# Memory layer: order of TensorE's slot, and where the sine products of the rotation are made

**Profiler page.** The page is one execution under the profiler, slowest core; times in us unless marked ns, Lnnn a source line. Parts: engine busy times, 40 slices in busy tenths (PEclk is TensorE's granted clock), DMA queues, the critical chain, the costliest instruction groups (busy, mean ns, idle before and its releaser), DMA issues. The chain is left out here.

```text
span 3033.3 us, 81234 instructions
## 1 busy us (share of the span) xinstructions
PE 2420.3 (80%) x31568; PEld 1718.7 (57%) x31568; DVE 1778.3 (59%) x5682; ACT 1421.4 (47%) x3528; POOL 810.0 (27%) x808
## 2 busy tenths in 40 slices
PE   2459975679943899999899996958888988888777
PEld 1238973459941244444344445946666666666677
DVE  4463336653343765565655533349888888888633
ACT  1236653246641254444444453635544544444354
POOL 0006651016650000000000001734433434443245
PEclk8559997759975798898888885979999999999878
DMA  3001120011136010111111000121111111111112
GB/s 114 0 28 44 49 83 11 0 38 48 48 104 198 20 50 17 39 32 33 27 28 32 17 1 35 48 78 51 45 42 45 45 42 45 45 45 45 47 32 88
DMA packets 81517, 139.79 MB, mean 46 GB/s; under 512 B 18484, under 2 KB 37597, under 8 KB 78718
## 3 DMA queue, kind: packets, MB, share of 16 engines
q1 hardware_dynamic: 67326, 106.35, 11.1%
q0 software_dynamic: 13824, 28.34, 3.2%
HBM read 69.69 MB, written 35.18 MB: 35 GB/s over the span
## 5 line engine op out<-in xcount | busy, mean ns | idle before, releaser
L1211 ACT ACTIVATE ca_pt<-ca_ps 128x512 f32<-128x512 f32 (+3 forms) x768 | 353.5, 491 | 422.1 <-PE ca_ps L1298 279.5
L568 PE MATMUL ffn_ps<-ffn_xst,ffn_up_w 128*128 128x128 f32 x3456 | 430.0, 279 | 0.2 <-issue 0.2
L568 PEld LDWEIGHTS ffn_ps<-ffn_xst,ffn_up_w 128*128 128x128 f32 x3456 | 411.9, 195 | 1.2 <-issue 1.2
L682 DVE TENSOR_TENSOR ffn_hid<-ffn_sg,ffn_ps 128x512 f32<-128x512 f32 x216 | 148.5, 687 | 362.6 <-PE ffn_ps L568 361.3
L1410 DVE TENSOR_REDUCE ca_m_far<-ca_ps 128x1 f32<-128x128 f32 (+5 forms) x384 | 238.8, 622 | 165.1 <-PE ca_ps L1274 161.2
L409 POOL MEMSET ffn_later<- 128x128 f32 x4 | 0.8, 206 | 1239.0 <-POOLq L42 1239.0
L1274 PE MATMUL ca_ps<-ca_stacks 72*128 72x512 bf16 (+3 forms) x768 | 235.7, 375 | 57.6 <-DMA ca_stacks<-scratch_piece 36.5
L440 POOL DMA_INDIRECT ffn_xs<-ffn_x,ffn_token_at x216 | 209.6, 970 | 253.8 <-DVE ffn_token_at L665 189.1
L1606 POOL TENSOR_TENSOR im_pt_e<-im_pt,im_own 128x512 f32<-128x512 f32 x128 | 162.5, 1269 | 430.3 <-DVE im_pt L1864 430.3
L1294 PE MATMUL ca_ps<-ca_stacks 75*128 75x512 bf16 (+3 forms) x768 | 261.8, 360 | 6.5 <-ACT ca_pt L1211 3.6
L445 POOL DMA_INDIRECT ffn_y<-ffn_ys,ffn_result_at x216 | 210.8, 976 | 154.6 <-DVE ffn_ys L688 147.6
(11 more groups left out here) (313 smaller groups left out, 4683.1 us busy)
## 6 DMA issues: line engine op xcount, KB each, us to landing
im_mates<-im_t SPq DMA_DIRECT2D x256, 128.0 KB, 2.4
ca_stacks<-scratch_piece SPq DMA_DIRECT2D x96, 192.0 KB
ffn_got<-ffn_y SPq DMA_DIRECT2D x48, 256.0 KB, 5.7
ffn_x<-ffn_xn SPq DMA_DIRECT2D x32, 256.0 KB, 2.0
scratch_piece<-ca_piece SPq DMA_DIRECT2D x24, 256.0 KB, 2.9
w_w<-in_L_ffn_experts_w_dram SPq DMA_DIRECT2D x2, 2048.0 KB, 12.1
scratch_toeplitz<-scratch_bias SPq DMA_DIRECT2D x2, 2048.0 KB, 14.2
ffn_xs<-ffn_x,ffn_token_at POOLq DMA_INDIRECT x216, 2.5
```

Source lines behind the costliest of these rows:

```text
L568: last = nc.tensor.matmul(ps[:, bank, j * P:j * P + P], up_w[:, n % WS, first + j * P:first + j * P + P], xst[:, n % 2, :], start=True, st ...
L1211: nc.scalar.activation(pt[:, i % 8, lo - c0:hi - c0], ps[:, tile_bank(i), lo - c0:hi - c0], ACT.Exp, scale=SCALE).then_inc(p_ready, 1)
```

**Timings so far.**

| what | before |
|---|---|
| time, median of 3 runs | 3032.69 us (3019.01 to 3058.39) |
| profiled execution, own time / span | 3034.97 us / 3033.3 us |
| busy over the span: PE, DVE, ACT, POOL | 2420.3, 1778.3, 1421.4, 810.0 us |
| granted TensorE clock, mean over the span | 0.846 |
| one line of the memory layer's slots (L1882, x128): first and last start | 2044.0 and 2846.1 us |
| busy in 2300 to 2400 us: PE, DVE, ACT, POOL | 87.04, 86.67, 50.12, 39.93 us |
| POOL in 2000 to 2800 us, waiting for the mates' DMA | 66.0 us in 55 waits |

**Computes.**

```python
def rope(t, pos):                      # pairs of neighbouring features are turned
    t2 = t.reshape(t.shape[:-1] + (d // 2, 2))
    rot = jnp.stack((-t2[..., 1], t2[..., 0]), axis=-1).reshape(t.shape)
    return t * cos + rot * sin

def step(carry, inp):
    mem, z = carry
    q_s, k_s, v_s, qn_s, kn_s = inp    # rotated q, k; v; q and k without rotation
    scores = jnp.where(mask, jnp.einsum('bhnd,bhmd->bhnm', q_s, k_s) * SCALE, -jnp.inf)
    sdpa = jnp.einsum('bhnm,bhmd->bhnd', jax.nn.softmax(scores, axis=-1), v_s)
    sq = elu1(qn_s)
    mem_out = jnp.einsum('bhnk,bhkv->bhnv', sq, mem) / (jnp.einsum('bhnk,bhk->bhn', sq, z)[..., None] + 1e-06)
    out = beta * mem_out + (1.0 - beta) * sdpa
    sk = elu1(kn_s)
    prev_v = jnp.einsum('bhnk,bhkv->bhnv', sk, mem) / jnp.einsum('bhnk,bhk->bhn', sk, z)[..., None]
    mem = mem + jnp.einsum('bhnk,bhnv->bhkv', sk, v_s - prev_v)
    z = z + sk.sum(axis=2)
    return ((mem, z), out)

out = o @ w_out                        # o: outputs of all segments, side by side
```

**Patch.** The order of TensorE's work in a slot is changed to two parts: what reads the last slot's results (`score`, `weigh`, `prev`, `num`), then the rest (`learn`, `project`, `lift_values`, `lift_keys`, `product`). `remember` moves from the head of VectorE's slot into the middle of `recall`, for one slot earlier. `sines` goes from VectorE: ScalarE copies the projections to SBUF (`xs`), the DMAs move that copy to the partner rows, and GpSimd multiplies with the sine table and adds. `t2` has one buffer, `xs` two. The blocks of the last output tile are taken in four parts of two head pairs each, in slots N + 1 to N + 4. At the layer's start the gate's exponentials come after the input's normalisation on ScalarE and VectorE.

```diff
                 for k in range(N):
-                    sp.wait_ge(S["t2_ready"], k + 1)
+                    sp.wait_ge(S["xs_ready"], k + 1)
                     if k >= 2:
-                        sp.wait_ge(S["rope_ready"], k - 1)
+                        sp.wait_ge(S["t2_ready"], k - 1)
                     for odd in range(2):
-                        sp.dma_start(mates[1 - odd:P:2, k % 2, :], t2[odd:P:2, k % 2, :]).then_inc(mates_ready[k % 2], 16)
+                        sp.dma_start(mates[1 - odd:P:2, k % 2, :], xs[odd:P:2, k % 2, :]).then_inc(mates_ready[k % 2], 16)
...
                 def rotate(k):
+                    pool.wait_ge(mates_ready[k % 2], 32 * (k // 2 + 1))
+                    if k:
+                        pool.wait_ge(S["rope_ready"], k)
+                    seg = lambda ap: ap.rearrange("p (n t) -> p n t", t=SEG)
+                    nc.gpsimd.tensor_tensor(seg(t2[:]), seg(mates[:, k % 2, :]), bc(cs[:, 1, :], 4 * P // SEG), ALU.mult).then_inc(S["t2_ready"], 1)
                     if k >= 2:
                         pool.wait_ge(S["scored"], k - 1)
                     pool.wait_ge(S["ab_used"], k + 1)
-                    pool.wait_ge(mates_ready[k % 2], 32 * (k // 2 + 1))
-                    nc.gpsimd.tensor_tensor(rope_qk[:, k % 2].rearrange("p a b -> p (a b)"), t1[:], mates[:, k % 2, :], ALU.subtract).then_inc(S["rope_ready"], 1)
+                    pool.wait_ge(S["t2_ready"], k + 1)
+                    nc.gpsimd.tensor_tensor(rope_qk[:, k % 2].rearrange("p a b -> p (a b)"), t1[:], t2[:], ALU.add).then_inc(S["rope_ready"], 1)
...
                 def features(k):
                     act.wait_ge(S["proj_ready"], k + 1)
+                    if k >= 2:
+                        act.wait_ge(mates_ready[k % 2], 32 * (k // 2))
+                    nc.scalar.activation(xs[:, k % 2, :], b_qk, ACT.Copy).then_inc(S["xs_ready"], 1)
...
                     if 0 <= k - 2 < N:
                         prev(k - 2)
+                        num(k - 2)
+                    if 0 <= k - 3 < LEARNED:
+                        learn(k - 3)
+                    if k + 1 < N:
+                        project(k + 1)
                     if 0 <= k < N:
                         lift_values(k)
-                    if 0 <= k - 2 < N:
-                        num(k - 2)
-                    if k + 1 < N:
-                        project(k + 1)
-                    for i, n in products.get(k, ()):
-                        product(k, i, n)
-                    if 0 <= k - 3 < LEARNED:
-                        learn(k - 3)
-                    if 0 <= k < N:
                         lift_keys(k)
+                    for p, b in products.get(k, ()):
+                        product(k, p, b)
...
-                def sines(k):
+                def cosines(k):
                     dve.wait_ge(S["er_ready"], k + 1)
-                    if k >= 2:
-                        dve.wait_ge(mates_ready[k % 2], 32 * (k // 2))
-                    nc.vector.tensor_tensor(seg(t2[:, k % 2, :]), seg(b_qk), tab(1), ALU.mult).then_inc(S["t2_ready"], 1)
-
-                def cosines(k):
                     if k:
                         dve.wait_ge(S["rope_ready"], k)
...
                     nc.vector.tensor_reduce(nm[:], s1[:], AX_X, ALU.max, negate=True).then_inc(S["nm_ready"], 1)
+                    if 0 <= j - 1 < LEARNED:
+                        remember(j - 1)
                     dve.wait_ge(S["rd_ready"], j + 1)
...
                 for k in range(N + 5):
-                    if 0 <= k - 4 < LEARNED:
-                        remember(k - 4)
                     if k < N:
-                        sines(k)
+                        cosines(k)
                     if 0 <= k - 3 < N:
                         sums(k - 3)
-                    if k < N:
-                        cosines(k)
                     if 0 <= k - 3 < N:
                         shares(k - 3)
```

More of the change, by code:

```diff
@@ L1493, in memory_layer @@
         ee, rr = s.sb("ee", [P, 4 * P]), s.sb("rr", [P, 4 * P])
-        t1, t2, mates = s.sb("t1", [P, 4 * P]), s.sb("t2", [P, 2, 4 * P]), s.sb("mates", [P, 2, 4 * P])
+        t1, t2 = s.sb("t1", [P, 4 * P]), s.sb("t2", [P, 4 * P])
+        xs, mates = s.sb("xs", [P, 2, 4 * P]), s.sb("mates", [P, 2, 4 * P])
         rope_qk = s.sb("rope_qk", [P, 2, 2 * PB, P])
@@ L1513, in memory_layer @@
         b_out = ps[:, UP:UP + BATCH, OUT:OUT + P]
-        names = ("rows_loaded", "gate_loaded", "loaded", "made", "g_ready", "setup", "xn_ready", "turned", "xt_ready", "proj_ready", "t2_ready", "mates_even", "mates_odd",
+        names = ("rows_loaded", "gate_loaded", "loaded", "made", "g_ready", "setup", "xn_ready", "turned", "xt_ready", "proj_ready", "xs_ready", "t2_ready", "mates_even", "mates_odd",
                  "ab_used", "er_ready", "el_ready", "rope_ready", "lift_ready", "lifted", "scored", "recalled", "s1_ready", "rd_ready", "nm_ready",
@@ L1540, in values_of @@
             return lift[:, j % NQ, 0].rearrange("p (h d) -> p h d", h=QH)
[L1544 to L1556, removed]
+        parts = [(i, 4 * n, 4) for i in range(W // 4 - 1) for n in range(2)] + [(W // 4 - 1, PB * q, PB) for q in range(NQ)]
+        products, added_in = {}, {}
+        for p, (i, first, count) in enumerate(parts):
+            for b in range(BATCH):
+                slot = GROUP * (i + 1) + 4 + (2 if i < W // 4 - 2 else 1) * (first + b)
+                if count == PB:
+                    slot = N + 1 + first // PB
+                products.setdefault(slot, []).append((p, b))
+            added_in[slot] = p
+        sums_by = [sum(at < k for at in added_in) for k in range(N + 6)]
         def idle(*_):
@@ L1598, in _ @@
                 pool.wait_ge(S["made"], 13)
+                pool.wait_ge(S["loaded"], 80)
                 def spread(j):
@@ L1624, in _ @@
                 act.wait_ge(S["rows_loaded"], 32)
-                act.wait_ge(S["gate_loaded"], 16)
-                nc.scalar.activation(gate[:, 1, :], gate[:, 0, :], ACT.Exp, scale=-1.0)
-                nc.scalar.activation(gate[:, 2, :], gate[:, 0, :], ACT.Exp).then_inc(S["g_ready"], 1)
                 for c in range(2 * BATCH):
@@ L1632, in _ @@
                                          scale=lncol[:, 0:1], bias=lncol[:, 1:2]).then_inc(S["xt_ready"], 1)
+                act.wait_ge(S["gate_loaded"], 16)
+                nc.scalar.activation(gate[:, 1, :], gate[:, 0, :], ACT.Exp, scale=-1.0)
+                nc.scalar.activation(gate[:, 2, :], gate[:, 0, :], ACT.Exp).then_inc(S["g_ready"], 1)
                 def copy_out(j):
@@ L1696, in weigh @@
                         pe.wait_ge(S["ot_copied"], j)
-                    if j >= LEARNED:
+                    if sums_by[j + 4]:
                         pe.wait_ge(S["x_ready"], sums_by[j + 4])
@@ L1736, in project, with product @@
                     last.then_inc(S["proj_ready"], 1)
-                def product(k, i, n):
-                    half, b = n // 4, n % 4
+                def product(k, p, b):
+                    i, first, count = parts[p]
                     pe.wait_ge(S["ot_copied"], min(k - 3, N))
[L1741 to L1747, removed]
+                    pe.wait_ge(S["mem_ready"], min(k - 2, LEARNED))
+                    if p:
+                        pe.wait_ge(S["x_ready"], p)
+                    for f in range(first, first + count):
+                        last = nc.tensor.matmul(b_out[:, b, :], oT[:, i % 2, f, b].rearrange("p s t -> p (s t)"), wo[:, f, :], start=(f == first), stop=(f == first + count - 1))
                     last.then_inc(S["out_ready"], 1)
@@ L1808, in _ @@
                 norm.dve_rstd(dve)
[L1809 to L1812, removed]
                 for c in range(2 * BATCH):
@@ L1819, in _ @@
                     last.then_inc(S["xn_ready"], 1)
+                dve.wait_ge(S["g_ready"], 1)
+                dve.wait_ge(S["made"], 13)
+                nc.vector.tensor_scalar_add(gate[:, 1:3, :], gate[:, 1:3, :], 1.0).then_inc(S["setup"], 1)
+                dve.wait_ge(S["setup"], 1)
                 dve.wait_ge(S["loaded"], 80)
@@ L1888, in recall, with add @@
                     nc.vector.tensor_tensor(sorted_heads(m1[:, r]), num_view[:, :, :, 0:D], over(dn[:], D), ALU.mult).then_inc(S["m1_ready"], 1)
[L1890 to L1895, removed]
+                def add(p):
+                    tile, first, count = parts[p]
+                    dve.wait_ge(S["out_ready"], BATCH * (p + 1))
+                    if p:
+                        dve.wait_ge(S["x_ready"], p)
                     rows = g.X[:, tile:NT:SEQ // P, :]
-                    if half:
-                        dve.wait_ge(S["x_ready"], 2 * tile + 1)
                     nc.vector.tensor_tensor(rows, rows, b_out, ALU.add).then_inc(S["x_ready"], 1)
-                    if half:
-                        dve.wait_ge(S["x_ready"], 2 * tile + 2)
+                    if first + count == H // 2:
+                        dve.wait_ge(S["x_ready"], p + 1)
```

(4 more changed lines are left out.)

**After the run.** New time over old: 1.0191, so slower.

| what | before | after |
|---|---|---|
| time, median of 4 runs | 3033.58 us (3019.01 to 3058.39) | 3093.28 us (3078.98 to 3111.03) |
| ratio after / before, 95% interval | | 1.0191 [1.0105, 1.0277] |
| profiled execution, span | 3033.3 us | 3109.3 us |
| the layer, from its first `im_std` to the next layer's `ffn_std` | 853.0 us | 913.8 us |

What follows compares the result with a forecast made beforehand. The prediction took GpSimd's 6.2 us ring to bound full-clock slots and TensorE the others; a mean slot of 6.4 us against 6.32 gave +10 us, start and tail -4 us: 3040 us, between 2980 and 3095.

Steps and rivals of the forecast that it cites:

- The ring that was named: Memory layer at full clock: three GpSimd operations, then the next cosine product through single-buffered t1, take 6.2 us per slot.
- the three operations: GpSimd in a memory-layer slot: spread 1.27 us, sine product 1.27 us and joining 1.33 us run one after another.
- the way from the cosine product's start to the transpose's end: VectorE and TensorE in a memory-layer slot: 1.89 us until the transpose that the next spread awaits ends.
- the handovers: GpSimd's ring: about 0.4 us for handovers and a VectorE operation slipping in between two of GpSimd's.
- just what a slot takes now: Memory layer near full clock: the 6.2 us ring equals the present slot, taken as 100 / 16 = 6.25 us.
- the gain on VectorE and TensorE: Memory-layer slot: VectorE loses the sine product, about 0.68 us, TensorE its wait for the update; GpSimd's ring takes the gain.
- The mean slot: Whole memory layer: a mean slot takes 6.4 us against 6.32 before, adding 10 us.
- to free TensorE from a wait: Memory-layer slot: the change takes from TensorE its wait for the memory's update; no separate size given.
- "Slower" by the held-up subtraction: Subtraction into `uu` sits out two GpSimd operations, delaying every slot 0.7 us: +90 us, 3125 us; over 2% slower 0.18.
- The slots bound by TensorE at the low clock: Low-clock memory-layer slots, like those with an output projection block, stay bound by TensorE's unchanged work.
- The earlier normalisation and the last output tile in four parts: Ends of the memory layer: the reordered start and shorter tail save 4 us.

**Why the prediction came out as it did.**

The forecast was 3040 us, within 2%, with 2980 to 3095 us as its range; measured were 3093.28 us, ratio 1.0191. A rise of about 7 us was forecast and 60 us came, just inside the upper edge of the range. The ring that was named is there and as long as forecast. What it costs was mis-sized, and a second loss, TensorE's stops, was not in the sum at all; that the time still fell into the range is in part luck.

**The main cause.** It is the third GpSimd operation of 1.28 us in each slot, the sine product. With that part of the change alone the kernel took 3075 us (1.0127 of before). It holds VectorE in two ways:

- *The ring through the single buffer of the cosine products.* Spread, sine product and joining run one after another on GpSimd, and only then may the next cosine product start. With the whole change VectorE stood idle for 0.71 us (median) before that product in the undisturbed slots (those at full clock throughout and without a stop of TensorE), and began it 0.10 us after the joining's end in over nine tenths of them: there the ring is what a slot takes.
- *The held-up subtraction.* GpSimd's operations run beside VectorE's subtraction into `uu`, which has two SBUF inputs. It was longer than 0.5 us in 115 of 128 slots, against 49 before, and its mean went from 697 to 1107 ns; all 115 ended 0.28 us after the end of the GpSimd operation that they met (76 times the sine product, 38 times the joining, once the spread). The quotients and the scores follow it.

With two buffers for the cosine products, which opens the first tie alone, the kernel took 3085 us, 8 us less and not told apart by the intervals: the subtraction still took 1011 ns and undisturbed slots 6.03 us. With one input of the subtraction in PSUM as well, the whole change took 3019 us, 0.9941 of before, the subtraction 422 ns in every slot and undisturbed slots 5.50 us. So both ties had to go. The second was not opened alone; as the first by itself sets the undisturbed slots, little can be expected of that, but it is not shown. The Trainium skill, in "SBUF — State Buffer", section "SBUF: two separate sides", says that a VectorE operation with two SBUF inputs and a GpSimd operation that reads SBUF take turns, each for its whole length. The traces here agree: 420 to 424 ns with one SBUF input, up to 1544 ns with two.

**The ring, right in size.** The forecast said that GpSimd's three operations and the single buffer of the cosine products close a ring of 6.2 us. Undisturbed slots took 6.22 us, 40 of 50 between 6.1 and 6.3, and 6.23 us with the sine products' part alone. Its terms were off by little and the errors cancelled: in the slot read, the three operations took 3.82 us (3.87 forecast), the way from the cosine product's start to the transpose's end 2.09 us (1.89) and the handovers 0.31 us (0.4).

**The step that failed: "just what a slot takes now".** The forecast set the ring of 6.2 us against 100 / 16 = 6.25 us for a slot of the kernel before, counted in a stretch at a clock of 0.97, so that the gain on VectorE and TensorE and the new ring would even out. That average holds two slots of 8.5 and 8.6 us that touched the lower clock; the other 14 slots of the stretch took 5.99 us on average. Over the layer, undisturbed slots of before took 5.79 us in the median, 5.93 us on average. So the ring added 0.3 to 0.4 us to an undisturbed slot. With the sine products' part alone their mean was 6.27 us: (6.27 - 5.93) x 93 = 32 us, about all that the layer grew by in that run (29 us); there the chain behind the held-up subtraction can end together with the ring, so the two are not told apart in it. The mean slot was forecast at 6.4 us; with the whole change it was 866.1 / 127 = 6.82 us.

**What the forecast did not have: TensorE's stops.** The new order puts `num`, one of the memory's answers, and `learn`, the memory's update, 64 short instructions each, back to back behind `prev`, the other answer. TensorE stopped in the middle of its runs 43 times for 1.0 us on average, 41 of them in these two, always at the same remainder of its instruction number by 256, and went on 1.0 to 1.6 us after the next 16 KB of instructions had landed. With the order's part alone there were 48 stops and the kernel took 3056 us (1.0062); with the sine products alone there were none. So the order's part, which was to free TensorE from a wait, cost 22 us rather than gaining. That the stops are what it costs is likely and not shown: with long matmuls put between `num` and `learn` the stops of the order's part fell from 52.5 to 25.2 us, and the kernel took 3100 us instead of 3056, as `remember` then waited for `learn`, 57.5 us in place of 27.5, and for causes that stay open. The Trainium skill, in "Runtime: NRT & Kernel Launch", section "Instruction fetch mechanics", says that instructions come in blocks of 16 KiB, 256 at a time, and that the cost of passing from one block to the next is mostly hidden. The blocks agree with this trace; hidden it was in the kernel before, and in the changed one not: 44.0 us of stops.

**"Slower" by the held-up subtraction.** The forecast gave as the way to a slower kernel that the subtraction, 0.43 us long by itself (427 ns is its median in the kernel before), sits out two GpSimd operations in every slot, +90 us. It sat out one in nearly every slot, and its mean rose by 0.41 us, 52 us over 128 slots. This is not to be added to what the ring costs: in undisturbed slots VectorE stood idle for another 0.71 us behind it. So the way named as the less likely one is there at little over half its size, beside the ring and not in its place.

**The slots bound by TensorE at the low clock, and the ends of the layer.** Slots that touched the lower clock took 7.31 us on average before (34 of them) and 7.10 after (40), so they were no longer than before. The earlier normalisation and the last output tile in four parts were put at -4 us: from `im_std` to the first projection it is 13.3 us instead of 15.2, and from the last spread to the next layer's `ffn_std` 15.6 instead of 18.2. That is -4.4 us, as forecast; but with the sine products' part alone, which leaves the last tile as it was, the second stretch was 16.6 us too, so only some 1 us of it is the four parts' doing.

**What stays open.** The kernel before has its own held-up subtractions, (697 - 422) x 128 = 35 us by the rows, so a part of the 66 us that moving its input to PSUM gave (3085 to 3019) was there to be had without the change; that move was not tried in the kernel before, nor without the second buffer for the cosine products. So the 3019 us, and the 3002 us of the sine products' part with both ties open, show that the loss is gone, and not that making the sine products on GpSimd gains anything by itself. The lower clock lay over 99 us of the slots before that move and over 31 us after it, which may be some 11 of the 66 us (an estimate from how much longer the slots that touched it were). And the stops sum to 52 us where the order's part cost 22 us: what makes the difference was not found.

**What to carry to other kernels.**

When work moves to GpSimd, ask what ring its chain closes through a single buffer, and which VectorE operations with two SBUF inputs now run beside it; here a second buffer and one input in PSUM freed them. Where two ties have nearly the same length, opening one shows little (8 us here, 74 us for both). Compare a new floor with the undisturbed slots of before, not with a mean over a stretch that holds the slow ones. On TensorE, long runs of tiny matmuls may outrun the arrival of instructions, as they seem to here: look for "issue" in the middle of one line's run.

**What the runs showed of the hardware that was not expected.**

- TensorE stopped 43 times for 1.0 us on average where `prev`, `num` and `learn`, 192 short instructions, follow one another, always at the same place in a block of 256 instructions and until 1.0 to 1.6 us after the next 16 KB of instructions had landed; 0.6 us of long matmuls in front of `learn` cut the stops from 48 to 31 and their sum from 52.5 to 25.2 us.
- A held-up VectorE subtraction sat out one GpSimd operation and not two that stood back to back: in each of the 115 slots where it was held up it ended 0.28 us after the end of the one that it met. In the slot shown the next GpSimd operation began 0.17 us after that end; this gap is as long where no subtraction is held up, so GpSimd gave up nothing for it that the traces show.
